# FFN integers moved out of PSUM as four-byte words, with a matmul that removes their offset

## The edit

The copy out of PSUM becomes a plain copy of 512 four-byte words, each a pair of half-precision numbers, with the offset 1536 left in them. The down product therefore has 1536 times the column sums of the integer down weights too much. A ninth matmul for each block takes it off: its stationary operand is a matrix that is -1536 everywhere, its moving operand `wd_part`, which holds the down weights summed over their eight row blocks. The down weights and the transposed integers are float16 instead of bfloat16. The sums and the constant matrix are made once, at the start.

```diff
-        wd_q = sb("wd_q", [P, INNER // P, C], bf16)
+        wd_q = sb("wd_q", [P, INNER // P, C], f16)
+        wd_part = sb("wd_part", [P, C], f16)
+        neg_half = sb("neg_half", [P, P], f16)
...
-        hq_t = sb("hq_t", [P, 2, 8, P], bf16)
+        hq_t = sb("hq_t", [P, 2, 8, P], f16)
...
+                pool.memset(neg_half[:, :], -HALF_ONE)
...
             def hidden_integers(b, j):
...
-                sc.activation(flat(hq_t[:, j, :, :]), (pt, pu)[j][:, :].bitcast(f16), ACT.Identity,
-                              bias=magic_n[:, 0:1]).then_inc(hqts_ready, 1)
+                sc.activation(flat(hq_t[:, j, :, :]).bitcast(f32), (pt, pu)[j][:, :], ACT.Copy).then_inc(hqts_ready, 1)
...
             def gate_product(b, u):
...
-                        pe.wait_ge(dve_setup, 5)
+                        pe.wait_ge(dve_setup, 6)
...
             def down(b, j):
...
                 for n in range(INNER // P):
-                    last = mm(pg[:, 0:C], hq_t[:, j, n, :], wd_q[:, n, :], start=n == 0, stop=n == INNER // P - 1)
-                last.then_inc(down_ready, 1)
+                    mm(pg[:, 0:C], hq_t[:, j, n, :], wd_q[:, n, :], start=n == 0, stop=False)
+                mm(pg[:, 0:C], neg_half[:, :], wd_part[:, :], start=False, stop=True).then_inc(down_ready, 1)
...
                 if i == 4:
                     for k, n in enumerate((2, 1, 0)):
                         weight_clipped(k, n)
+                    dve.wait_ge(dve_setup, 3)
+                    with nc.allow_low_precision(reason="sums of eight integers"):
+                        v.tensor_reduce(out=wd_part[:, :], in_=wd_q[:, :, :].rearrange("p n c -> p c n"), axis=AX,
+                                        op=ALU.add).then_inc(dve_setup, 1)
```

## The computation

```python
def _act_quant(x):
    scale = 127.0 / clip(max(abs(x), axis=-1, keepdims=True), 1e-05)
    return clip(round(x * scale), -128.0, 127.0) / scale

def _weight_quant(w):
    scale = 1.0 / clip(mean(abs(w)), 1e-05)
    return clip(round(w * scale), -1.0, 1.0) / scale

def _bitlinear(x, w):
    return einsum('bsi,oi->bso', _act_quant(x), _weight_quant(w))

def _L0_ffn_ref(x, w_gate, w_up, w_down):      # w_gate, w_up [1024, 256], w_down [256, 1024]
    gate = silu(_bitlinear(x, w_gate))
    up = _bitlinear(x, w_up)
    return _bitlinear(gate * up, w_down)

x = _layernorm(x + _L0_attn_ref(x, ...))
x = _layernorm(x + _L0_xattn_ref(x, ctx, ...))
x = _layernorm(x + _L0_ffn_ref(x, w_gate, w_up, w_down))
```

## The kernel as it stood

| | |
|---|---|
| median of three runs | 1149.05 us (1148.81 to 1152.4) |
| span of the profiled execution, first to last instruction | 1147.4 us (its own time is not among the three) |
| TensorE matmul, busy | 1010.2 us, 88% |
| VectorE, busy | 961.8 us, 84% |
| ScalarE, busy | 890.4 us, 78% |
| GpSimd, busy | 632.7 us, 55% |
| mean granted TensorE clock | 0.961 |
| wait of ScalarE for the transposed attention output, 400 to 1000 us | 19.0 us in 19 times |

### Its profile

One profiled execution on the slowest core, in us unless ns is written; L12 is line 12 of the kernel. 1 busy time (PEld: TensorE's weight loads), 2 busy tenths in 40 slices (PEclk: granted clock), 3 DMA queues, 4 the chain that ended last, 5 costly groups with the idle time before them and its releaser, 6 DMA issues. The chain is left out here.

```text
span 1147.4 us, 21276 instructions
## 1 busy us (share of the span) xinstructions
PE 1010.2 (88%) x6434; PEld 749.6 (65%) x6466; DVE 961.8 (84%) x2345; ACT 890.4 (78%) x1654; POOL 632.7 (55%) x1145
## 2 busy tenths in 40 slices
PE   2548899999999999999999999999999999998774
PEld 2336676777776676677776676677776676676551
DVE  2785899998999999999999999998899999895543
ACT  4265788888888888888888888888888888886755
POOL 4364655555566655655565665555566665654300
PEclk7788999999999999999999999999999999998986
DMA  6001101111011111111001111111001111100000
GB/s 228 19 4 24 25 25 33 33 35 34 8 30 34 34 33 33 33 34 34 15 23 35 34 33 33 34 34 35 17 21 34 35 33 33 33 17 12 13 10 18
DMA packets 83109, 36.90 MB, mean 32 GB/s; under 512 B 54837, under 2 KB 82485, under 8 KB 82997
## 3 DMA queue, kind: packets, MB, share of 16 engines
q1 hardware_dynamic: 82997, 35.56, 11.6%
HBM read 24.62 MB, written 8.39 MB: 29 GB/s over the span
## 5 line engine op out<-in xcount | busy, mean ns | idle before, releaser
L500 POOL TENSOR_TENSOR veps<-mv,ln_eps 128x2 f32<-128x2 f32 x96 | 18.9, 197 | 266.1 <-DVE mv L1115 266.1
L945 PEld LDWEIGHTS pb<-v_blk,p_t 128*128 128x128 f32 (+1 forms) x1280 | 149.4, 193 | 9.7 <-ACT p_t L704 9.7
L945 PE MATMUL pb<-v_blk,p_t 128*128 128x51 f32 (+2 forms) x1280 | 152.7, 276 | 2.1 <-ACT p_t L704 2.1
L675 ACT ACTIVATE gate_silu<-pg,gate_scale 128x512 f32<-128x512 f32 x128 | 88.0, 687 | 57.4 <-PE pg L989 55.9
L704 ACT ACTIVATE p_t<-pb 128x512 f32<-128x512 f32 x160 | 90.8, 589 | 43.8 <-PE pb L925 25.4
L1300 DVE TENSOR_REDUCE m_pad<-pb 128x4 bf16<-128x308 f32 x256 | 114.3, 469 | 10.4 <-PE pb L900 10.3
L1237 DVE TENSOR_TENSOR hid<-gate_silu,pu 128x512 f32<-128x512 f32 x128 | 87.7, 685 | 24.6 <-PE pu L989 20.5
L615 ACT ACT_TABLE_LOAD x74 | 94.9, 1283 | 1.3
L1123 DVE SCALAR_TENSOR_TENSOR mix<-dx,vec,x_t 128x256 f32<-128x256 f32 x192 | 86.1, 508 | 5.7 <-POOL dx L557 5.7
L564 POOL TENSOR_TENSOR den_cur<-e_cur,bb 128x512 f32<-128x512 f32 x32 | 37.8, 1182 | 94.1 <-DVE bb L1179 94.0
L850 PE MATMUL pk<-mix,w_sb 128*128 128x256 f32 x256 | 71.8, 407 | 17.0 <-DVE mix L1123 8.8
(11 more groups left out here) (180 smaller groups left out, 2923.6 us busy)
## 6 DMA issues: line engine op xcount, KB each, us to landing
x_t<-xt SPq DMA_DIRECT2D x32, 256.0 KB, 2.8
x_tok<-x SPq DMA_DIRECT2D x32, 256.0 KB, 3.1
out<-outb SPq DMA_DIRECT2D x32, 256.0 KB, 3.4
ctx_t<-ctxt SPq DMA_DIRECT2D x32, 77.0 KB, 3.2
w_sb<-wts SPq DMA_DIRECT2D x8, 256.0 KB, 6.6
v_blk<-v_sb SPq DMA_DIRECT2D x128, 9.6 KB
hid<-wg SPq DMA_DIRECT2D x1, 1024.0 KB, 7.5
hid_int<-wu SPq DMA_DIRECT2D x1, 1024.0 KB, 9.7
```

The lines of the kernel that those rows point to most:

```text
L675: sc.activation(gate_silu[:, u % 2, :], pg[:, :], ACT.Silu, scale=gate_scale[:, u // 2:u // 2 + 1]).then_inc(sil_ready, 1)
L945: last = mm(pb[j][:, c0:c0 + NHEAD[n] * VW], p_t[0:k, q, s, j * P:(j + 1) * P], v_blk[p][0:k, g, n, 0:NHEAD[n] * VW], start=q == 0 and s == 0,
```

## On the chip

The edit hardly moved the run time (+0.36%).

The changed kernel takes 1154.23 us, median of 20 runs, against 1149.72 us for the kernel before in 20 runs beside it. The ratio is 1.0036, 95% interval 1.0025 to 1.0047, so it is slower by 2.9 to 5.4 us. The profiled execution has a span of 1150.1 us (before 1147.4) and took 1152.12 us.

The account below looks back on a forecast made before the run. It took VectorE, almost without a gap, to wait for the later output projection: about 3 us in 32 elements, partly paid back by ScalarE's 0.1 us per element, setup and drain near zero. This gave 1151 us, between 1144 and 1156.

Parts of the forecast that it names:

- the case that was held likeliest: Whole kernel: time within 0.3% of the kernel before, chance 0.43, against faster 0.25 and slower 0.32.
- ScalarE's saved time lies off the path: ScalarE's two conversions: 1.1 us saved per element, 35 us in 32, little of it on the path.
- an extra matmul costs up to 0.1 us per element, about 3 us: RWKV output projection: ends 0.13 us later, so VectorE's residual waits up to 0.1 us per element, about 3 us in 32.
- the repayment: Layer norm's application on ScalarE: starts when its negated mean is ready, gaining 0.1 us per element, partly offsetting the matmul.
- The strongest way to the other side: Layer norm's start paces the loop; saved ScalarE time gains 0.3 us per element, about 10 us, ending at 1140 us; faster 0.25.
- The setup and the drain sum to near zero: Start and end of the kernel: their changes together add nearly nothing to the time.

## Review

### Why the prediction was right, and where its terms were off

The forecast was 1151 us, 0.2% slower and most likely (0.43) within 0.3%, with a range of 1144 to 1156 us. The kernel came out at 1154.23 us against 1149.72, 0.36% slower (0.25 to 0.47%): inside the range, in the direction foreseen, and somewhat past the case that was held likeliest. Positions in a step (the time in which the loop moves on by one batch element) are counted from ScalarE's copy of the attention output.

**The main cause is one of the two added matmuls per batch element.** The one of the first token block stands in TensorE's order between the two halves of the RWKV output projection. It delays the second half by 0.11 us, and VectorE, which starts the residual only 0.04 us after that half ends (597.83 + 1.03 = 598.86 against 598.90 in a step of the kernel before), starts it 0.10 us later. VectorE makes up none of it: where TensorE later waits for VectorE, it went on 10.40 us into the step before and goes on at 10.50 now. So the step grows by 0.11 to 0.12 us, from 32.20 to 32.32, which is 3.5 to 3.8 us in 32 steps, within the measured 2.9 to 5.4. With only this matmul left out, the step was 32.20 us and the time 1149.11 us. With only the other one left out, it was 32.31 us and 1152.91 us. With this one kept but issued earlier, in TensorE's wait for the normalised attention, it was 32.20 us and 1149.39 us. A lower clock is not the cause: the mean granted TensorE clock of the profiled executions was 0.961 before and 0.967 after, and 0.961 both with this matmul left out (step 32.20 us) and in a variant with both matmuls and long copies (step 32.32 us).

**That ScalarE's saved time lies off the path was right.** The conversions got 33.5 us shorter in all, and the layer norm's application behind them waited 41.2 us for its negated mean in place of 12.8 (38.0 us with the matmul on the path left out, so about 25 us of the longer wait are saved time). With the conversions made 27.7 us longer again and both matmuls kept, the step stayed at 32.32 us and the kernel took 1154.36 us.

**That an extra matmul costs up to 0.1 us per element, about 3 us, was right in place and size.** The forecast saw that the output projection would end later and that VectorE's residual waits for it. A ninth matmul behind eight adds 0.11 us (it starts at 599.96 and the next product at 600.07), not the 0.13 that dividing a group of eight by eight gave: the record of one matmul lasts 0.27 us, and eight that start 0.11 us apart take 7 x 0.11 + 0.27 = 1.04. The forecast named two added matmuls and put the second at nothing without a reason. That came out right, by luck as far as the forecast's text goes: the second delays TensorE by 0.09 us, and the next transposes wait 0.15 us for VectorE without it, so the delay ends there.

**The step that failed is the repayment:** the forecast let ScalarE win back up to 0.1 us per element (1151 us is 2 us above the 1149.05 it started from, not 3), because ScalarE would reach the layer norm's application early and start it when the mean is ready. The application starts 6.38 us into the step in either trace. The mean's own end plus the time to pass it on already set this start; what looked like 0.1 us of slack (ready at 599.88, start at 599.99) was that passing on. In the kernel after, the mean ends at 601.80 + 0.19 = 601.99 and the application starts at 602.12, 0.13 us later although ScalarE has been idle for 0.79 us. Without this repayment the forecast's own cost of about 3 us stands, near the 3.5 to 3.8 us that the steps show.

**The strongest way to the other side did not happen.** It held that the layer norm's application paces the loop and follows ScalarE. It follows VectorE's statistics and GpSimd's mean, so a ScalarE that is 0.8 us early only waits.

**The setup and the drain sum to near zero, as said.** The column sums take VectorE 3.62 us at 86.1 us, and the first copy of the attention output still comes at 110.34 us, against 110.51 before. The 31 steps from the first copy of the attention output to the last take 1000.79 us before and 1003.43 us after, 2.6 us more, and the span grows by 2.7. That is less than 31 times 0.11 = 3.4, because in both traces single steps differ from the others, at the two ends by up to 2.3 us and in the middle by up to 0.35 us.

What stays open: the two kernels without the cost on the path (that matmul left out, or issued earlier) came out 0.13 and 0.17% below the kernel before in time, with intervals that reach 1.0002 and 0.9999. Their steps are the same 32.20 us and their spans are 1147.6 and 1148.9 us against 1147.4, so the traces show no gain.

### What to carry to other kernels

When engines run a fixed order, price an added instruction by the place where it stands: look at who waits for the next result of that engine, and how soon after that result it starts, here 0.04 us. The same matmul cost 0.11 us in one place of the step and nothing in two others, and moving it ahead into a known wait got all of it back. A gap between a producer's end and a consumer's start is slack only if it is larger than what the same pair shows when the consumer is known to have been idle.

### What the runs showed of the hardware

A ScalarE copy from PSUM to SBUF pays by the element and not by the byte: 512 four-byte words took 593 ns and the same bytes as 1024 half-precision words 1018 ns, which is (1018 - 593) / 512 = 0.830 ns for each further element. The Trainium skill, page "ScalarE: Activation LUTs", section "Step-by-step: what each stage is for", states 0.833 ns per element for fp32 and bf16 alike; the traces agree, with float16 in the place of bf16.

Taking the constant off in the conversion had its own price, which the forecast had not seen: with a bias read from a tile it took 1110 ns, as a plain copy of as many elements 1018 ns, 92 ns less. The Trainium skill, page "ScalarE: Activation LUTs", section "What ACT_TABLE_LOAD costs", gives about 93 ns for each operand that is read from a one-column tile; the 92 ns agree, though the function and the output type changed with the bias and no run parts them.

With its first matmul issued early (at 561.80 us), bank `pg` kept an accumulation open for some 5 us, until the eight products that start at 566.23, with matmuls into other banks in between; the step was no longer for it, 32.20 us.
